# Attention's entry reordered, and the scaled heads added to the residual by GpSimd instead of VectorE

## The edit

On TensorE, the spread of head 0's scores is cut into pieces; those of the first eight tiles run before the last tile's scores are made. ScalarE instead of VectorE copies the score columns out of PSUM, and the two small scalings of them move on VectorE behind head 0's passes. ScalarE does Relu and Exp of steps 0 and 1 before it copies out the features of tiles 8 and 9. The additions of heads 0, 1 and 2 to the residual move from VectorE to GpSimd, with a semaphore of its own for the last head.

```diff
--- before.py
+++ after.py
@@ -392,6 +392,7 @@
         attn = sem("attn")
         attn_used = sem("attn_used")
         head_out = sem("head_out")
+        last_out = sem("last_out")
         stored = sem("stored")
 
 
@@ -561,7 +562,10 @@
 
             def store_head(h):
 
-                sp.wait_ge(head_out, h + 1)
+                if h < HEADS - 1:
+                    sp.wait_ge(head_out, h + 1)
+                else:
+                    sp.wait_ge(last_out, 1)
                 move(out.rearrange("(t p) f -> p t f", p=P)[:, :, h * LAT:(h + 1) * LAT], selfs[:, :, h * LAT:(h + 1) * LAT], stored)
 
             load_head_rows(1)
@@ -717,6 +721,11 @@
 
             pool.wait_ge(agg_mm, agg_before(GAT))
             pool.memset(hh[:, :, :, LAT:LAT + 1], 1.0).then_inc(gat_in, 1)
+            pool.wait_ge(x3_in, 16)
+            for h in range(HEADS - 1):
+                pool.wait_ge(head_scaled, h + 1)
+                x = selfs[0:P, :, h * LAT:(h + 1) * LAT]
+                pool.tensor_tensor(x, scaled, x, ALU.add).then_inc(head_out, 1)
 
 
         @block.tensor
@@ -1038,6 +1047,20 @@
 
                 node_scores(NT - 2)
                 transpose_tile(GAT, NT - 1)
+
+                def spread_piece(h, first, last):
+
+                    for at in range(first, last, 512):
+                        bank, col = divmod(at, 512)
+                        end = min(at + 512, last, (bank + 1) * 512)
+                        mm = pe.matmul(ps[:, 5 * (1 - h % 2) + bank, col:col + end - at], lhsT=ident[0:8, h:h + 1].broadcast_to([8, 128]),
+                                       rhs=score_rows[:, at:end], start=True, stop=True)
+                    return mm
+
+                pe.wait_ge(agg_out, agg_before(GAT))
+                pe.wait_ge(score_row, 1)
+                spread_piece(0, 0, 512)
+                spread_piece(0, 512, 8 * P)
                 node_scores(NT - 1)
 
                 def spread_scores(h):
@@ -1068,10 +1091,10 @@
                     pe.transpose(ps[0:2 * NT, top_bank(h), 256:256 + P], score2[0:P, h].rearrange("p v t -> p (v t)"),
                                  ident[0:P, 0:P]).then_inc(top_transposed, 1)
 
-                pe.wait_ge(agg_out, agg_before(GAT))
                 pe.wait_ge(hT_ready, NT * (GAT + 1))
                 pe.wait_ge(score_row, 2)
-                spread_scores(0)
+                spread_piece(0, 8 * P, 1024)
+                spread_piece(0, 1024, NODES).then_inc(adrow_mm, 1)
                 for t in range(NT):
                     last = pe.transpose(ps[0:P, 3, 8 * t:8 * t + 8], score_rows[:, t * P:(t + 1) * P], ident[0:8, 0:8])
                 last.then_inc(columns_ready, 1)
@@ -1322,16 +1345,8 @@
                     act.activation(head_rows[0][v][:, 0:8 * P].rearrange("p (n c) -> p n c", n=2), ps[:, b0:b0 + 2, 0:4 * P], ACT.Copy)
                     act.activation(head_rows[0][v][:, 8 * P:NODES], ps[:, b0 + 2, 0:2 * P], ACT.Copy).then_inc(headrow_ready, 1)
 
-            copy_ad_row(1)
-            for t in range(NT):
-                high_part(GAT, t)
-                if t == 1:
-                    copy_ad_row(2)
-                if t == 3:
-                    copy_head_rows()
-                if t == 5:
-                    copy_ad_row(3)
-
+            act.wait_ge(columns_ready, 1)
+            act.activation(score[0:P].rearrange("p t v -> p (t v)"), ps[0:P, 3, 0:8 * NT], ACT.Copy).then_inc(score_copied, 1)
             def copy_top_rows(h):
 
                 act.wait_ge(top_transposed, h)
@@ -1352,13 +1367,32 @@
                 if t == 0:
                     last.then_inc(head_scaled, 1)
 
-            copy_top_rows(1)
-            for i in range(HEADS * NT):
+            def weigh(i):
+
                 h, k = divmod(i, NT)
                 act.wait_ge(below, i + 1)
                 act.activation(pos_t[0:P, i % 3], pos_t[0:P, i % 3], ACT.Relu, bias=minus_slope_dst[0:P, k, h:h + 1]).then_inc(above_zero, 1)
                 act.wait_ge(above_zero, i + 1)
                 act.activation(pos_t[0:P, i % 3], pos_t[0:P, i % 3], ACT.Exp, scale=-1.0).then_inc(expd, 1)
+
+            copy_ad_row(1)
+            for t in range(NT):
+                if t >= NT - 2:
+                    weigh(t - NT + 2)
+                high_part(GAT, t)
+                if t == 1:
+                    copy_ad_row(2)
+                if t == 3:
+                    copy_head_rows()
+                if t == 5:
+                    copy_ad_row(3)
+
+            for i in range(HEADS * NT):
+                h, k = divmod(i, NT)
+                if i >= 2:
+                    weigh(i)
+                if i == 0:
+                    copy_top_rows(1)
                 if k == TOP_ROWS_AT + 1 and 1 <= h < HEADS - 1:
                     copy_top_rows(h + 1)
                 if h and 2 <= k <= 6:
@@ -1761,11 +1795,6 @@
                     for t in range(NT):
                         epilogue(l, t)
 
-                dve.wait_ge(columns_ready, 1)
-                step(dve.tensor_copy(score[0:P].rearrange("p t v -> p (t v)"), ps[0:P, 3, 0:8 * NT]))
-                dve.engine_nop().then_inc(score_copied, 1)
-                dve.tensor_scalar(minus_rest_dst[0:P], score[0:P, :, 0:4], SLOPE - 1.0, None, ALU.mult)
-                dve.tensor_scalar(minus_slope_dst[0:P], score[0:P, :, 0:4], -SLOPE, None, ALU.mult)
 
                 def tile_top(h, t):
 
@@ -1806,6 +1835,9 @@
                         tile_top(h, t)
                     if h == 0:
                         dve.engine_nop().then_inc(first_tops, 1)
+                        dve.wait_ge(score_copied, 1)
+                        dve.tensor_scalar(minus_rest_dst[0:P], score[0:P, :, 0:4], SLOPE - 1.0, None, ALU.mult)
+                        dve.tensor_scalar(minus_slope_dst[0:P], score[0:P, :, 0:4], -SLOPE, None, ALU.mult)
                     finish_tops(h)
                 dve.wait_ge(x3_in, 16)
                 dve.wait_ge(adrow_ready, HEADS - 1)
@@ -1822,12 +1854,6 @@
                     step(dve.reciprocal(rden[0:P], rden[0:P]))
                     dve.engine_nop().then_inc(shares_ready, 1)
 
-                def add_head(h):
-
-                    dve.wait_ge(head_scaled, h + 1)
-                    x = selfs[0:P, :, h * LAT:(h + 1) * LAT]
-                    dve.tensor_tensor(x, scaled, x, ALU.add).then_inc(head_out, 1)
-
                 def finish_head(h):
 
                     head_shares(h)
@@ -1836,7 +1862,7 @@
                         c0 = (t % 3) * (LAT + 1)
                         x = selfs[0:P, t, h * LAT:(h + 1) * LAT]
                         last = dve.scalar_tensor_tensor(x, ps[0:P, b0 + t // 3, c0:c0 + LAT], rden[0:P, t:t + 1], x, ALU.mult, ALU.add)
-                    last.then_inc(head_out, 1)
+                    last.then_inc(last_out, 1)
 
 
                 def attention(count, ready):
@@ -1854,8 +1880,6 @@
                         dve.tensor_tensor(attn_t[0:P, i % 2], pos_t[0:P, i % 3], count(i), ALU.mult).then_inc(attn, 1)
                         if h and k == 1:
                             head_shares(h - 1)
-                        if h and k == 8:
-                            add_head(h - 1)
                         if i < 2 * NT and i % 2 == 0:
                             tile_top(HEADS - 1, i // 2)
                         if i == 2 * NT - 1:
```

## What the kernel has to compute

```python
h = jnp.maximum(_layernorm(x, axis=-1), 0.0)
x = x + _L3_gnn_ref(h, edge_index_t, L3_gnn_W, L3_gnn_a)

def _L3_gnn_ref(x, edges, W, a):
    h = jnp.einsum('hif,ni->hnf', W, x)
    src, dst = edges[:, 0], edges[:, 1]
    h_src, h_dst = h[:, src], h[:, dst]
    a_src, a_dst = (a[:, :latent_dim], a[:, latent_dim:])
    logits = jnp.einsum('hl,hel->he', a_src, h_src) + jnp.einsum('hl,hel->he', a_dst, h_dst)
    lw = jax.nn.leaky_relu(logits, negative_slope=0.2).T
    seg_max = jax.ops.segment_max(lw, src, num_segments=n_nodes)
    ex = jnp.exp(lw - seg_max[src])
    denom = jax.ops.segment_sum(ex, src, num_segments=n_nodes)
    attn = ex / denom[src]
    msg = attn[:, :, None] * jnp.transpose(h_dst, (1, 0, 2))
    agg = jax.ops.segment_sum(msg, src, num_segments=n_nodes)
    return agg.reshape(n_nodes, num_heads * latent_dim)
```

## The kernel as it stood

| | before |
|---|---|
| median of three runs | 1567.27 us |
| the profiled execution: its time, its span | 1562.99 us, 1561.4 us |
| TensorE busy | 1469.1 us (94%) |
| VectorE busy | 771.9 us (49%) |
| ScalarE busy | 381.3 us (24%) |
| GpSimd busy | 303.6 us (19%) |
| mean granted TensorE clock | 0.977 |

### One profiled run, no edit

How to read it: one execution, slowest core, us unless ns; L and a number is a source line. 1 busy time by engine, 2 the same in 40 slices (tenths; PEclk the granted TensorE clock), 3 DMA queues, 4 the chain that set the end, 5 groups by cost and what they waited for, 6 DMA issues and landing times.

```text
span 1561.4 us, 14355 instructions
## 1 busy us (share of the span) xinstructions
PE 1469.1 (94%) x5653; PEld 869.4 (56%) x5653; DVE 771.9 (49%) x1119; ACT 381.3 (24%) x610; POOL 303.6 (19%) x308
## 2 busy tenths in 40 slices
PE   4998999999999999999999999999999999997776
PEld 2344555557854567744444444457457457645676
DVE  6433799897782123322113145222112215598997
ACT  1132333333202122210001000110110112226785
POOL 3888888800000011101000111000000011100000
PEclk9999999999999999999999999999999999798999
DMA  9988354444440032273000232810010013200021
GB/s 228 280 261 257 86 134 107 113 138 162 135 135 0 0 104 83 80 152 101 0 0 0 87 86 79 167 61 1 0 57 5 1 28 85 77 36 33 34 62 39
DMA packets 57105, 136.59 MB, mean 87 GB/s; under 512 B 17886, under 2 KB 29488, under 8 KB 56403
## 3 DMA queue, kind: packets, MB, share of 16 engines
q1 hardware_dynamic: 23964, 75.92, 16.6%
q0 software_dynamic: 18800, 47.76, 11.8%
q10 hardware_dynamic: 14270, 11.94, 2.8%
HBM read 109.33 MB, written 22.93 MB: 85 GB/s over the span
## 4 chain that ended last, share of the span: by engine, by line
PE 75%; DVE 10%; issue 5%; DMA 4%; POOL 3%; ACT 1%; ACTq 1%; SPq 0%; DVEq 0%; POOLq 0%
PE ps L815 33%; PE ps L889 11%; PE ps L896 11%; PE ps L902 9%; PE ps L789 5%; DVE arena L1854 3%; POOL edge_table L668 3%; DMA arena<-in_L_gnn_basis 2%; PE ps L809 2%; DVE arena L1456 2%; DVE max_t L1773 1%; DMA adj_count<-arena 1%; PE ps L866 1%; PE ps L766 1%; PE ps L772 1%
## 5 line engine op out<-in xcount | busy, mean ns | idle before, releaser
L815 PE MATMUL ps<-arena 128*125 128x512 f32 x1360 | 610.8, 600 | 0.0
L815 PEld LDWEIGHTS ps<-arena 128*125 128x125 f32 x1360 | 250.0, 190 | 283.9 <-issue 283.6
L668 POOL DMA_INDIRECT edge_table<-arena x160 | 221.2, 1382 | 74.0 <-issue 73.7
L889 PE MATMUL ps<-arena 125*125 125x512 f32 x400 | 172.7, 592 | 0.0
L896 PE MATMUL ps<-z_rel,wide 125*125 125x512 f32 x720 | 170.0, 396 | 1.9 <-DVE z_rel L1530 1.6
L896 PEld LDWEIGHTS ps<-z_rel,wide 125*125 125x125 f32 x720 | 132.9, 186 | 35.6 <-DVE z_rel L1530 2.4
L1456 DVE SCALAR_TENSOR_TENSOR arena<-arena,att 128x1024 f32<-128x1024 f32 x116 | 143.0, 1278 | 7.3 <-DMA arena<-in_L_gnn_basis 6.9
L902 PE MATMUL ps<-z_sage,counts 125*125 125x512 f32 x600 | 146.0, 402 | 0.0
L1105 PE MATMUL ps<-arena 125*125 125x129 f32 x800 | 105.3, 293 | 34.3 <-DVE arena L1854 33.7
L789 PE MATMUL ps<-arena 128*128 128x512 f32 x240 | 115.3, 628 | 17.3 <-DMA arena<-in_L_gnn_basis 9.7
L1192 ACT ACTIVATE arena<-ps 128x500 f32<-128x500 f32 x80 | 46.5, 582 | 342.0 <-PE ps L809 342.0
(11 more groups left out here) (204 smaller groups left out, 1369.0 us busy)
## 6 DMA issues: line engine op xcount, KB each, us to landing
arena<-in_L_gnn_basis SPq DMA_DIRECT2D x120, 512.0 KB, 5.0
x_resid<-arena POOLq DMA_DIRECT2D x30, 250.0 KB, 2.7
adj_weight<-arena ACTq DMA_DIRECT2D x50, 122.1 KB
counts<-adj_count POOLq DMA_DIRECT2D x1, 6103.5 KB, 34.7
arena<-adj_weight SPq DMA_DIRECT2D x2, 2929.7 KB
arena<-x_resid POOLq DMA_DIRECT2D x20, 250.0 KB, 3.2
arena<-in_L_gnn_W POOLq DMA_DIRECT2D x4, 1024.0 KB, 6.6
arena<-gat_rows SPq DMA_DIRECT2D x6, 625.0 KB, 4.6
```

Source lines behind the costliest of these rows:

```text
L668: pool.indirect_dma_start(table_d, bass.IndirectOffsetOnAxis(slot[:, c:c + 1], 0), rec[:, c, :], None, bounds_check=last_slot, oob_is_err= ...
L815: last = pe.matmul(bank, lhsT=hT_tile(g)[:, k, :], rhs=w(k), start=(k == 0), stop=(k == KT - 1))
L889: last = pe.matmul(bank, lhsT=adjacency[:, t, k * P:(k + 1) * P], rhs=zfull[0:P, k, :], start=(k == 0), stop=(k == NT - 1))
```

## Timing with the edit

About level: a run takes 0.28% less time than it did.

| | before | after |
|---|---|---|
| median of 20 runs each | 1565.72 us (1563.22 to 1568.39) | 1561.72 us (1555.28 to 1564.79) |
| ratio after / before | | 0.9972, 95% interval 0.9963 to 0.9981 |
| the profiled execution: its time, its span | 1562.99 us, 1561.4 us | 1555.28 us, 1553.7 us |
| VectorE busy | 771.9 us | 775.6 us |
| GpSimd busy | 303.6 us | 311.9 us |

The kernel became faster by 4.0 us between the medians (0.28% by the ratio), less than half of the 11 us that were forecast. The profiled execution of after is the fastest of its 20, so the difference of the two spans, 7.7 us, flatters the change; the medians are what it brings.

What follows compares the result with a forecast made beforehand. VectorE was taken to bound the kernel from about 1359 to 1549 us. Gains of 8.6 + 1.4 + 1.3 + 0.3 = 11.6 us, less 0.6 us for new waits, gave 1556.3 us, range 1550 to 1562 us.

Steps and rivals of the forecast that it cites:

- the three additions taken off VectorE: Heads 0 to 2 residual additions moved to GpSimd: two give back about 1.4 us each, the third about 0.3 us.
- The third addition: Last of the three moved additions: gives back about 0.3 us, because ScalarE already holds VectorE there (0.26 us wait before it).
- the strongest way to the other side: GpSimd's additions hold VectorE up and delayed TensorE gives back the entry: about 1569 us; slower by over 0.3% had chance 0.03.
- The entry, forecast at 8.6 us: Before the first product: VectorE's first pass about 3 us earlier and the 5.64 us wait gone, together about 8.6 us.
- The wait of 5.64 us before the first product: VectorE waiting while ScalarE copies features, loads the Exp table and does the first Relu and Exp; should vanish.
- The 0.6 us taken off for new waits at the start of the steps: Start of the steps, where ScalarE and VectorE meet more closely: small new waits, 0.6 us off the gain.
- The first pass, forecast about 3 us earlier: VectorE's first pass after its 10.39 us idle: about 3 us earlier, not 5, as early pieces delay the last scores.
- TensorE's wait of 2.57 us for head 0's passes: TensorE idle at the entry for VectorE's head 0 passes: 2.57 us, shrinking with the earlier first pass.

## Looking back

### Why the prediction was wrong

**The size was wrong, because one term had the wrong sign.** The forecast was 11 us of gain; 4.0 us were measured (1565.72 to 1561.72 us). The time lies in the forecast range, by 0.3 us and by luck: the forecast started from a base of 1567.27 us, and the kernel before came out at 1565.72 us. The gain is under half of the forecast.

**The step that failed: the three additions taken off VectorE give back about 3 us (1.4, 1.3 and 0.3 us in its sum).** They cost about 5 us instead, and this is the main cause of the outcome. With the whole new entry but the additions left on VectorE, the kernel took 1556.71 us, 9.9 us less than before; with only the additions moved, it took 1572.98 us, 6.4 us more than before. In the trace of the changed kernel each GpSimd addition (3.03 to 4.14 us) holds up one VectorE instruction until it is done: three of them took 4.04, 4.17 and 4.16 us instead of 1.52 and 1.45 us. That is 2.52 + 2.72 + 2.71 = 7.95 us. Against it stand only 2 x 1.40 us for the first two additions, which makes 5.15 us; the stretch of the 40 steps grew by 5.19 us, from 135.96 to 141.15 us.

**The third addition.** The forecast gave it 0.3 us, as ScalarE held VectorE there. That it gives next to nothing fits the sum above, but by way of TensorE: before the change it ran its last 60 matmuls without a gap from 1545.82 us on, and VectorE's third addition, at 1547.40 us, held none of them up. So VectorE did not bound the kernel up to 1549 us, as the forecast had it, but only up to about 1546 us. After the change, though, the stall at the third GpSimd addition counts in full: TensorE stood idle for 3.17 us instead of 0.46 us, and VectorE then waited 1.26 us for it before its last product. The rows, before and after:

```profile
1545.82 6.95 PE L1105 MATMUL ps<-arena 125*125 125x129 f32 x60 [0.46 <-DVE arena L1854]
```

```profile
1535.31 2.46 PE L1128 MATMUL ps<-arena 125*125 125x129 f32 x20 [3.17 <-DVE arena L1880]
```

**The mechanism of the stall.** The forecast named GpSimd's additions holding VectorE up as the strongest way to the other side, but put 3% on a slower kernel and nothing of it into the sum. It had also thought the GpSimd addition several times longer than VectorE's 1.49 us; at 3.03 us it is about twice as long, and twice was enough. With the additions left on VectorE and a spare GpSimd addition beside each, which no other engine waits for, VectorE was stalled at the same three points (3.46 and twice 3.58 us), and the median rose from 1556.71 to 1564.52 us. Three spare GpSimd fills in a row, which only write and were busy for 3.61 to 3.63 us each time, stalled nothing: the 40 steps took 135.98 us, as without them. So GpSimd shuts out these VectorE instructions, which have two tensor inputs in SBUF, when it reads SBUF, and neither its writing alone, nor its being busy, nor the semaphores do it. A GpSimd instruction that reads and does not write was not run, nor a VectorE instruction with one input in SBUF beside an addition. The Trainium skill, page "SBUF — State Buffer", section "Who interferes with whom", states it so: a VectorE instruction with two SBUF inputs contends with a GpSimd instruction that reads SBUF, not with one that only writes it. The runs agree: 4.04 to 4.17 us beside the moved additions, 3.46 to 3.58 us beside the spare ones, and 1.45 to 1.52 us beside the fills. The Trainium skill, page "SBUF — State Buffer", section "Summary: rules for kernel authors", says that the second of the two to issue is fully blocked until the first has finished. That agrees too: GpSimd's addition began at 1498.40 us and a product at 1498.58 us, and the product ended 1.32 us after the addition did.

**The entry, forecast at 8.6 us, was right within the noise.** It gave 9.9 us with the additions on VectorE (6 to 12 us by the interval), and 11.8 us in the kernel with the spare fills. The wait of 5.64 us before the first product went, as forecast: the table load and the first Exp lie beside the last passes. In three of the four traces with the whole new entry, two waits that the forecast did not count went with it, 0.67 and 0.61 us before the first two `smaller`, so that the stretch from the first pass to the first product shrank by 6.99 us, from 58.32 to 51.33 us. With the early Relu and Exp alone the kernel took 1559.71 us beside 1566.0 us before, and with the earlier spread alone 1559.55 us. The 0.6 us taken off for new waits at the start of the steps did not appear: with the additions on VectorE the steps took 135.98 us against 135.96 us.

**The first pass, forecast about 3 us earlier.** Counted from the last normalization statistics, before took 13.33 us to reach it, and five executions with the new entry took 7.86, 10.43, 10.62, 10.65 and 11.53 us. So it comes 1.8 to 2.9 us earlier in four of them and 5.5 us in the profiled execution of after. The difference goes with TensorE's clock. While the four early spread matmuls ran, the granted clock was 1.00 in that execution (the 2.4 GHz level) and they took 1.94 us; in the four others it was 0.50 to 0.59 (mostly the 1.2 GHz level) and they took 3.15 to 3.69 us. The last scores behind them took 1.02 us there and 1.83 or 1.84 us in the others.

**TensorE's wait of 2.57 us for head 0's passes**, forecast to shrink, was gone in all five traces with the new spread.

### What to carry to other kernels

Moving an elementwise operation to an idle GpSimd is no free relief for a VectorE that works on two SBUF tensors at a time: compare GpSimd's whole duration, from a row or a small run, with what VectorE saves, and subtract it from the gain. Here an addition of 3.03 us cost VectorE 2.72 us, and one of 2.44 us cost it 2.13 us, where 1.40 us were saved at best. Such a stall lies in the duration of single instructions and not in any idle time, so look for instructions that are longer than their neighbours of the same shape. And when a change has two independent parts, time each alone; here one part gave about 10 us and the other took 5 back.

### What the runs showed of the hardware that was not expected

GpSimd filling 125x1280 elements of SBUF (three fills in 3.62 us) left VectorE's instructions of 1.45 and 1.52 us untouched, while an addition of 2.44 us that reads the same area made one of them last 3.58 us. The exclusion works both ways: a GpSimd addition that met a product in flight took 4.14 us rather than 3.03 us, and with the spare additions it was 3.63 us rather than 2.44 us.

The fall of TensorE's clock at this entry does not come at the same place in each execution. In every one TensorE had idled for about 1.9 us before the eight matmuls that start at 1347 to 1350 us. The granted clock then fell to 0.50 (the 1.2 GHz level): its mean from 1347 to 1351 us was already 0.69 in one trace and still 1.00 in three. Between executions with the same entry the start of the first pass moved with it by up to 3.7 us. That may be a part of the spread of 9.5 us between the runs of after (1555.28 to 1564.79 us), but only one of these was traced, so this is not shown.
